# Identity products in the waits of the norms, and the router moved behind the first group of products in two expert stages

### Which function is being tuned?

```python
xn = norm(x)                                  # per token, over 256 values
p = softmax(xn @ Wrouter + bias)              # 8 scores for each token
topv, topi = top_k(p, 2); topv = topv / sum(topv)
comb = sum(one_hot(topi) * topv)              # weight of each expert
y = einsum('nei,eic->nec', silu(xn @ Wg[e]) * (xn @ Wu[e]), Wd[e])
out = x + einsum('ne,nec->nc', comb, y)       # plus the shared expert
```

### Which lines change?

`norm_turn` (six places) and `norm_transpose` (where it turns) now begin with products of the identity with itself, into a PSUM bank that the turning overwrites: six on entry, and six more once the first half's variance is there. In the latent attention it is two and two, and 16 more follow the last projection. In the two expert stages the first `up` runs ahead of the router.

```diff
+def warm(nc, out, ident, times):
+
+    for _ in range(times):
+        nc.tensor.matmul(out, ident[:, :], ident[:, :], start=True, stop=True)
...
         def _(pe):
+            if groups:
+                warm(nc, pt[:, 0, 0:P], ident, 6)
+                pe.wait_ge(s["var_ready"], 2)
+                warm(nc, pt[:, 0, 0:P], ident, 6)
             for g, (a, b) in enumerate(groups):
...
-def norm_turn(nc, pe, s, xn, ident, at):
-
+def norm_turn(nc, pe, s, xn, ident, at, filled=6):
+
+    warm(nc, at(0, 0)[:, 0:P], ident, filled)
+    pe.wait_ge(s["var"], 1)
+    warm(nc, at(0, 0)[:, 0:P], ident, filled)
     for g, (a, b) in enumerate(GROUPS):
...
+            up(0, 0, 0, True)
             router()
-            up(0, 0, 0, True)
             if LAG == 2:
                 up(0, 0, 1, True)
             pe.wait_ge(n["logit"], 1)
...
-                norm_turn(nc, pe, n, xn, ident, lambda g, k: pt[:, KC * g + k, :])
+                norm_turn(nc, pe, n, xn, ident, lambda g, k: pt[:, KC * g + k, :], 2)
...
                         last.then_inc(n["lat_mm"], 1)
+                pe.wait_ge(n["lat"], 1)
+                warm(nc, pm[:, 0, 0:P], ident, 16)
```

### Where does the old version spend its time?

How to read it: one execution, slowest core, us unless ns; L and a number is a source line. 1 busy time by engine, 2 the same in 40 slices (tenths; PEclk the granted TensorE clock), 3 DMA queues, 4 the chain that set the end, 5 groups by cost and what they waited for, 6 DMA issues and landing times. The chain is left out here.

```text
span 2011.8 us, 23576 instructions
## 1 busy us (share of the span) xinstructions
PE 1446.7 (72%) x8195; PEld 1138.9 (57%) x8195; DVE 1434.5 (71%) x2371; ACT 803.4 (40%) x1536; POOL 609.3 (30%) x403
## 2 busy tenths in 40 slices
PE   3797323469997825787747990697678979779797
PEld 3575102359997412344336980596347879656697
DVE  7576678798665459999944762687977467686666
ACT  5475220465552344554412540573133333333332
POOL 1400002121220028999815305225303231100310
PEclk9888555679998868898967995699888979878899
DMA  3511000111100003412044722000362110220110
GB/s 95 110 24 43 1 0 0 51 48 43 43 1 29 0 3 143 133 58 75 0 153 99 206 65 58 22 24 15 97 155 60 35 44 21 63 43 2 41 32 25
DMA packets 65313, 108.74 MB, mean 54 GB/s; under 512 B 34750, under 2 KB 43550, under 8 KB 63584
## 3 DMA queue, kind: packets, MB, share of 16 engines
q1 hardware_dynamic: 57218, 92.96, 15.9%
q0 software_dynamic: 6416, 9.29, 2.3%
q10 hardware_dynamic: 1562, 5.00, 0.9%
HBM read 83.82 MB, written 18.13 MB: 51 GB/s over the span
## 5 line engine op out<-in xcount | busy, mean ns | idle before, releaser
L2491 PE MATMUL c_pc<-c_st,ident 128*128 128x407 f32 x384 | 157.6, 560 | 50.2 <-POOL c_st L2454 42.9
L2446 POOL TENSOR_TENSOR c_dbub<-c_dub,c_bcb 128x814 f32<-128x814 f32 x96 | 169.7, 1792 | 16.3 <-DMA c_bcb<-s_bc 9.4
L2430 ACT ACTIVATE c_da<-s_delta,s_a 128x407 f32<-128x407 f32 x192 | 108.1, 594 | 115.0 <-DVE c_st L2538 100.0
L2491 PEld LDWEIGHTS c_pc<-c_st,ident 128*128 128x128 f32 x384 | 77.0, 208 | 128.7 <-POOL c_st L2454 60.1
L2534 DVE TENSOR_TENSOR_SCAN c_da<-c_da,c_dbub 128x814 f32<-128x814 f32 x60 | 110.6, 1843 | 1.7 <-POOL c_dbub L2446 1.7
L2113 DVE TENSOR_TENSOR e_sg<-e_sg,e_gate 128x444 f32<-128x444 f32 (+1 forms) x96 | 54.7, 570 | 49.3 <-ACT e_sg L2032 46.3
L2032 ACT ACTIVATE e_sg<-e_pu,e_b 128x444 f32<-128x444 f32 (+1 forms) x96 | 56.7, 591 | 80.3 <-PE e_pu L1958 74.8
L3185 DVE SCALAR_TENSOR_TENSOR dc_acc<-dc_pp,dc_cw,dc_acc 128x1311 f32<-128x1311 f32 x48 | 75.9, 1584 | 17.1 <-ACT dc_acc L3118 15.2
L1920 POOL TENSOR_TENSOR e_wlb<-e_wb,e_whb 128x1024 fp32r<-128x1024 f32 x16 | 42.2, 2658 | 127.3 <-ACT e_whb L2007 127.3
L2720 POOL DMA_INDIRECT me_xe<-m_xs,mt_rowsb x48 | 48.2, 1004 | 77.3 <-DVE mt_rowsb L2886 36.6
L2454 POOL TENSOR_TENSOR c_st<-c_st,c_bcb 128x814 f32<-128x814 f32 x36 | 68.7, 1909 | 4.6 <-DVE c_st L2531 4.6
(11 more groups left out here) (681 smaller groups left out, 4633.7 us busy)
## 6 DMA issues: line engine op xcount, KB each, us to landing
c_bcb<-s_bc SPq DMA_DIRECT2D x48, 407.0 KB, 4.0
m_wb<-in_m_w SPq DMA_DIRECT2D x16, 768.0 KB, 7.6
e_wb<-in_e_w SPq DMA_DIRECT2D x4, 2048.0 KB, 8.1
m_ys<-me_yb SPq DMA_DIRECT2D x16, 384.0 KB
d_z<-d_first ACTq DMA_DIRECT2D x11, 384.0 KB, 2.7
d_first<-d_z SPq DMA_DIRECT2D x11, 384.0 KB, 3.5
le_wb<-in_l_w_e SPq DMA_DIRECT2D x9, 384.0 KB, 3.1
de_wb<-in_d_w_e SPq DMA_DIRECT2D x8, 384.0 KB, 3.1
```

The costliest lines, as they stand in the source:

```text
L2430: last = nc.scalar.activation(da[k % 2][:, c * CH:(c + 1) * CH], delta[:, t, c0 + c, :], ACT.Exp, scale=a[:, n, c0 + c:c0 + c + 1])
L2446: nc.gpsimd.tensor_tensor(wide(dbu[k % DB][:, :]), du[:, t, c0:c0 + HC, :], bc[n][:, 0:1, :].broadcast_to([P, HC, CH]), ALU.mult).then_inc ...
L2491: last = nc.tensor.matmul(pc[:, c, 0:CH], ident[:, :], st[k % YB][:, c * CH:(c + 1) * CH], start=False, stop=(n == N - 1), skip_group_chec ...
```

### How fast was the old version?

| | |
|---|---|
| median of three runs | 2006.35 us (2004.81 to 2007.14) |
| the profiled execution | 2013.63 us, span 2011.8 us |
| TensorE busy | 1446.7 us, 72% of the span |
| VectorE busy | 1434.5 us, 71% |
| ScalarE busy | 803.4 us, 40% |
| GpSimd busy | 609.3 us, 30% |
| mean granted TensorE clock | 0.838 of full |

### What happened to the run time?

New time over old: 0.9979, so close to no change.

The changed kernel took 2003.82 us (median of 12 runs, 2000.55 to 2005.08) against 2006.77 us for the kernel before (12 runs, 2004.52 to 2013.23). The medians lie 0.15% apart; the ratio taken over all these runs is 0.9979, with an interval of 0.9970 to 0.9989. By it the changed kernel is faster by 0.21%.

What follows compares the result with a forecast made beforehand. VectorE was taken to set the pace in the norms and up to the last stage's first down-products; -5 + 0.9 + 2.5 + 0.5 gave about -1 us, so 2005 us, range 1996 to 2012.

Steps and rivals of the forecast that it cites:

- no difference that counts: Whole kernel: time within 0.2% of the kernel before, at 2005 us; chance 0.40, against 0.34 faster and 0.26 slower.
- The moved router delays the scores: Last expert stage: scores wait for the router behind up-products formerly hidden in VectorE's time; 2 to 3 us lost.
- The older stage was given -1 to +2 us: Older expert stage, router wholly at half clock before: a higher clock about pays for the move, -1 to +2 us.
- A full clock that holds through the router makes the older stage gain: Identity products raise the clock early in every norm, it holds through the router, older stage gains; kernel about 1998 us.
- Five norms give 5 us: Norms: turning ends sooner, about 1 us each, 2 us where TensorE is busy at 0.53 clock behind; 5 us saved.
- Four products in the latent attention lose 0.9 us: Latent attention's norm: TensorE comes late behind weights, four products stand in the way at 0.24 us each; 0.9 us lost.
- Sixteen products after the projections give nothing: Latent attention: 16 products after the projections end in idle time and leave a gap behind them; given nothing.

Runs made afterwards that it cites:

- the first experiments: Follow-ups set beside the kernel before, starting with identity products kept and router ahead (1994.26 us), then router moved without identity products (2015.47 us).

### Why was the prediction right in its time, and where its sum was off?

The prediction was 2005 us (1996 to 2012), with no difference that counts as the likeliest case. Measured were 2003.82 us, a ratio of 0.9979 (0.9970 to 0.9989) and so 0.21% less, and 2002.66 us in a second measurement, ratio 0.9976; the 0.2% that it drew as the line lies inside the first interval. The main cause of the outcome is two effects of opposite sign. Identity products in the norms keep or raise TensorE's clock and save some 16 us (with them alone, the router ahead as before, the kernel took 1994.26 us beside 2010.26 for the kernel before, ratio 0.9917). The router behind the first up-products takes 8 to 10 us of that back (the changed kernel took 2003.82 and 2002.66 us; between one trace of it and one with the router ahead lie 8.1 us, 4.1 of them in the older expert stage and 3.9 in the last). The kernel before had medians of 2006.77, 2010.26 and 2008.24 us in its three sets of runs, so that the same 1994.26 us lie 12.5 us under the lowest of them, and what is left of the saving is 3 to 6 us.

**The moved router delays the scores: right.** The prediction said that VectorE's chain of scores, choice and first product hangs on the router, that the up-products put ahead of it had been hidden behind that chain, and that the last stage would lose 2 to 3 us. The scores there came 17.9 us after the norm's first statistics, against 15.4 before (the up-products, put at 2.4 us from a stretch that is 2.6 us long, took 2.5 us), and the stage took 131.5 us against 129.3. The older stage was given -1 to +2 us; it came to 114.0 against 114.2 us. Its scores came 17.5 us after the first statistics against 18.5, and two small VectorE operations behind them took 0.9 us longer than before, a part of the balance that the prediction did not have.

**A full clock that holds through the router makes the older stage gain: wrong.** The prediction named this as the case in which the time ends near 1998 us. In the changed kernel's first trace the granted clock was 1.00 in both expert stages' norms and up-products and 0.92 and 0.85 through the two routers, and the older stage still took 114.0 us. In the traces it gains only with the router ahead (109.9 us). The rest of that case, an early full clock in every norm, was not met, as the norms below show.

**What the move really costs: not seen.** The prediction measured the move against the kernel before, whose older stage ran its router at half clock (8.25 us for 44 products). With identity products and the router ahead, the router takes 4.5 us and is done before VectorE has the low parts; the scores come at 14.9 us in both stages, which take 109.9 and 127.5 us. Against that, the move loses 4.1 and 4.0 us. In the last stage the first down-products come 3.8 us later: 3.0 us for the later scores, 0.4 and 1.1 us for two small VectorE operations (0.65 in place of 0.25 us, 1.59 in place of 0.52 us), less 0.65 us for a third that was slower with the router ahead. The 1.59 us operation, the product of the scores with their scale, ended 0.1 us after a GpSimd weight operation of 1.82 us that had started 0.3 us ahead of it. In all six traced stages with the router moved it took 1.59 to 1.61 us and lay so beside such a GpSimd operation; in all six with identity products and the router ahead it took 0.50 to 0.52 us, while GpSimd ran its additions into the residual. This agrees with the Trainium skill, SBUF — State Buffer, section "Who interferes with whom": a VectorE instruction with two SBUF inputs contends with a GpSimd instruction that reads SBUF. That the additions, which read SBUF too, left it at 0.5 us is not explained. So beside the kernel with the router ahead, moving a small chain later also moved it into another engine's way. The kernel before was not free of this: the same operation took 0.90 us in the older stage, again ending 0.1 us after a GpSimd weight operation, and 1.90 us in the last one, there beside the additions. When the last stage gains 1.8 us with identity products and the router ahead (129.3 to 127.5), this operation is 1.4 us shorter, and the scores come only 0.5 us earlier.

**Five norms give 5 us: undersized.** The failed term is the estimate of 1 us a norm and 2 us behind the gated layer's norm. At these rates five norms give 6 us and not 5, and six norms outside the two expert stages were filled. With identity products in the two expert stages alone, the router ahead, the kernel took 2006.14 us beside 2008.24 (0.2 to 5.6 us less by the interval), so that the other norms hold the larger part of the 16 us: an estimate of 14 us by the medians, and of 7 us or more by the far ends of the two intervals. In three of four traces with identity products, the granted clock was 1.00 in the first 20 us of the first attention's norm (0.50 to 0.72 in the first 12 us before). In the changed kernel's first trace the attention's first products of queries and keys began 42.3 us after the first statistics, 1.6 us sooner than before. That is the size that was forecast, but the clock matters further on. In two of three traces without identity products there (142.2 and 142.1 us for the stretch; the third 137.8), the attention behind ran 12 us and more at 0.50 with TensorE busy throughout; in none of four traces with them did it, and the stretch took 134.7 to 137.4 us. The delta layer's stretch went from 352.4 to 354.7 us without them to 348.8 to 349.9 us with them in three of four traces. In the gated layer 1.5 us came only where the clock held: with 1.00 in the 5 us behind the turning the stretch took 41.2 us, with 0.66 in the first trace of the changed kernel 42.7, as before (42.8). Not every norm was held at full clock: in those of the four experts, the scan, the 16 experts and the delta layer most identity products ran at half clock themselves (median 0.42 us an instruction, against 0.275 in the norms of the first attention, the gated layer and the two expert stages), and the stretch of the four experts shows no gain (239.9 to 241.3 us with them, 240.1 to 241.6 without).

The Trainium skill, TensorE: Matmul & The Clock Gate, section "What's actually happening", puts it as "the default state is throttled, and activity releases the throttle"; these traces agree for the norms of the first attention and the two expert stages, with a granted clock of 1.00 through the first 8 us (0.97 in the second half of them in one trace) where 1.6 us of identity products stood at the start and in the middle of the statistics, and 0.50 at the end of those 8 us without them.

**Four products in the latent attention lose 0.9 us: miscounted, the size not settled.** They were counted as four matmul instructions at 0.24 us; each is two, and they took 1.89 us on TensorE, which was late already behind its weights. From the fold to the first projection it was 7.4 to 7.8 us with them and 5.7 to 6.7 without; the turning behind them took 2.3 to 2.7 us with them and 2.3 to 3.3 without. The whole stretch took 152.4 to 153.0 us with them and 151.0 to 152.5 without. Without them and the sixteen products after the projections the kernel took 1994.31 us, which cannot be told from 1994.26.

**Sixteen products after the projections give nothing: right.** They ended 5.55 us ahead of the latent attention's first products, which took 9.18 us at half clock before and after.

The sum came out near the measurement by luck: the saving in the earlier norms was undersized (5 us in place of 7 to 14), the saving in the expert stages was not in the sum, and the loss by the move was set against the cold kernel, at 3 us in place of 8; these misses cancel. How the gain divides among the earlier norms is only as sure as single traces of stretches that vary by some us from run to run; that the half-clock stretch in the first attention depends on the identity products in its norm, and not on chance, was not isolated.

### What carries over to other kernels?

Judge a reordering against the kernel in which everything else of the change is already done: the same move cost 0 us in the older expert stage of the kernel before, where the router ran at half clock, and 4.1 us in the same stage with identity products in its norm. Ahead of a chain that another engine has to run, put the small product that starts the chain first, and fill that chain with the big ones. Idle products that hold the clock paid here in waits that TensorE had anyway; where it came late, they took 1.89 us of its time, of which the kernel's time shows nothing.

### What did the runs show that was not expected?

A filled norm can be worth more than its own turning. The kernel before spread over 2003.77 to 2016.7 us in the 17 runs beside the first experiments, and the kernel with identity products only over 1990.28 to 1994.45 us in 6. The half-clock stretch in the first attention of the kernel before, about 7 us of length by the table (142.2 against 135.0 us), is over half the size of that first spread; whether it causes the spread was not tested.

TensorE's clock also fell under a load: in both expert stages the 44 router products of 8 columns were followed by up-products at half clock in every trace with identity products (0.57 us for a product that takes 0.36 at full clock), though TensorE had hardly been idle. In the last expert stage of the changed kernel the granted clock was 1.00 from 1882.6 to 1886.6 us and 0.54 in the next 4 us, with TensorE busy throughout both. In the same stage with identity products and the router ahead it fell at the end of the router's 4.49 us and rose again within the first group of up-products.
